# A pre-norm attention and mixture-of-experts block: the last batch taken through all experts unrouted

## The chip, the cores and the metric

The kernel runs on one core of a Trainium2 chip. The metric is the device time of one execution in microseconds (us), lower is better. The engines are TensorE (PE in the profile; its weight loads are PEld), VectorE (DVE), ScalarE (ACT), GpSimd (POOL) and the DMA queues; SP is the engine that only issues transfers.

## The reference, cut to what matters

```python
x = x + attention(layernorm(x))              # 8 batches x 512 tokens x 128, 16 heads, causal
h = layernorm(x)
shared = down(silu(gate(h)) * up(h))         # 128 -> 256 -> 128, every token
probs = sigmoid(h @ router_w.T + bias)       # 8 experts
scores, indices = top_k(probs, 2)
scores = scores / scores.sum(-1)
w = zeros(tokens, 8); w[token, indices] += scores
combined = einsum('tei,eih,te->th', silu(gate_e(h)) * up_e(h), down_e, w)   # all 8 experts
x = x + shared + combined
```

An expert that a token did not pick has weight zero in `w`, so an expert may be run on all tokens of a batch, or only on those that picked it.

## The kernel before

The 4,096 tokens are 32 tiles of 128, four tiles to a batch. Everything is one program of *slots* `t`, written out by hand: each engine runs through the slots in order, and semaphores tie the engines together. Slots 0 to 127 are the 128 (batch, head) units of attention, finished ten slots later. From slot `FFN_AT` = 138 (L448) each slot is one *unit* `u = t - 138` of the feed-forward work. This text says "unit u" for that slot.

A unit is 128 intermediate rows x 512 tokens (a *whole* unit: one half of the intermediate size over one batch), or two slot tiles of 128 routed rows through both halves of one expert (a *quad* unit). Either way TensorE makes gate and up in split precision (three products, L1164 to L1166) and four slots later the down products (L1202 to L1204). Between them ScalarE takes the silu (L1358), VectorE multiplies gate and up (L1639), ScalarE rounds to 16 bits (L1363), VectorE takes the rest (L1642). `up` of unit u (L1168) waits until L1639 of unit u-3 is done (`DEEP`), `down` of unit u (L1218) until L1642 of unit u is done.

**Routing.** The batches form *parts* (`SPLITS`, L35): tiles 0 to 11, 12 to 23, 24 to 31. For each part VectorE finds both best experts of every token (`send_rows`, seven stages at slots from `SORT_LATE`), TensorE counts and ranks the choices ("count" L1132, "rank" L1142), VectorE turns that into a place in an expert-sorted buffer ("place" L1600, and "expert", which tells TensorE the expert of each slot tile). GpSimd sends each token's row twice, with indirect DMAs (L969), two per tile; SP transposes the sorted rows back in (L892, in order, waiting for all sends of a part); the units run; ScalarE copies each quad's result out of PSUM (L1353) and issues its store (L1367). When all of a part's results are stored, GpSimd fetches two rows per token (L978, two indirect DMAs per tile, in order; `FETCH_AT` L597 plans the first one three slots after the part's last down products), and VectorE adds them to `x_sb` with their weights (L1610, `combine`). Shared batches need none of this: VectorE adds the PSUM bank to `x_sb` (L1634). At the end SP stores the batches to `out` in the order 0 to 7, each once its shared part and its eight routed rows per four tiles are added.

**The order** (`ORDER`, L549): part 0 in 19 units, part 1 in 19, part 2 in 15, then eight shared batches in 16 units: 69 units.

**The last batch** (7) leaves attention only after unit 0. Its chain runs between the units at the steps of `LAST_STEPS` (L455): the softmax sums are gathered and inverted ("rinv"), spread by a product on TensorE ("spread" L1108), projected ("proj" L1102), normalised on VectorE ("stats" to "norm"), transposed on TensorE ("late" L1113), turned into router logits ("logits" L1124), and ScalarE takes the exponential ("exp" L1286, together with batch 6's). Exp and silu lie in different tables of ScalarE. TensorE's parts of this chain stand in its program at a fixed slot: if their input is late, TensorE waits there. They share one PSUM bank in turn (`T_USES`), and up to the last of them the down products have a single bank as well (`job_bank`, L592).

Of the kernel before, what the change touches and what calls it, by code (L numbers as in the profile page):

```python
# [14 lines left out]
P = 128  # L15
# [19 lines left out]
SPLITS = ((0, 12), (12, 24), (24, 32))  # L35
PARTS = len(SPLITS)
CHUNK = P // E
# [417 lines left out]
LAST_STEPS = {"gather": 1, "rinv": 2, "spread": 3, "mult": NEVER, "proj": 4, "stats": 4, "aggr": 4, "newton0": 5, "newton1": 5, "newton2": 5, "norm": 5, "late": 6, "late_copy": 7, "logits": 8, "exp": 9, "split": 10}  # L455
PART_STEPS = {"sort": 18, "weigh": 22, "count": 23, "rank": 27, "place": 27, "expert": 30, "send": 28}
LAST_PART_STEPS = {"sort": 9, "weigh": 10, "count": 11, "rank": 12, "place": 12, "expert": 13, "send": 13}
SORT_LATE = ((0, 0, 0, 1, 2, 3, 4), (0, 0, 0, 0, 1, 1, 1))


def step_at(name, b):

    if (name, b) == ("logits", B - 2):
        return step_at("rinv", b) - STEPS["rinv"] + LATE_LOGITS
    return PV_AT + H - GROUP + 2 + H * b + (STEPS if b < B - 1 else LAST_STEPS)[name]


def part_step_at(name, g):

    b = SPLITS[g][1] // TB - 1  # L470
    return step_at("rinv", b) - (STEPS if b < B - 1 else LAST_STEPS)["rinv"] + (PART_STEPS if b < B - 1 else LAST_PART_STEPS)[name]


def sort_at(k, g):

    return part_step_at("sort", g) + SORT_LATE[g == PARTS - 1][k]

# [11 lines left out]
def part_at(name, t):  # L489

    return next((g for g in range(PARTS) if part_step_at(name, g) == t), None)


def sorts_at(t):

    return [(g, k) for g in range(PARTS) for k in range(SORTS) if sort_at(k, g) == t]

# [51 lines left out]
ORDER = ("part", 0), ("part", 1), ("part", 2), ("shared", 8)  # L549
SHARED_ORDER = (6, 5, 0, 7, 1, 2, 3, 4)  # L550
# [9 lines left out]
class Unit:  # L560

    def __init__(self, batch, half, quad, a, n, job):
        self.batch, self.half, self.quad, self.a, self.n, self.job = batch, half, quad, a, n, job
        self.shared = quad is None
        self.width = N if self.shared else n * WIDE
        self.finishes = half == 1 if self.shared else True
        self.first_of_job = half == 0 if self.shared else a == 0
        self.last_of_job = half == 1 if self.shared else a + n == quad.n
# [3 lines left out]
for kind, n in ORDER:  # L572
    if kind == "shared":
        for _ in range(n):
            b = SHARED_ORDER[sum(1 for job in jobs if job[0] == "shared")]
            for half in range(2):
                units.append(Unit(b, half, None, 0, 0, len(jobs)))
            jobs.append(("shared", b))
    else:
        part_begins.append(len(units))  # L580
        for first in range(0, SLOT_TILES[n], 4):
            quad = Quad(len(quads), n, first, min(4, SLOT_TILES[n] - first))
            quads.append(quad)
            for a in range(0, quad.n, 2):
                units.append(Unit(None, None, quad, a, 2, len(jobs)))
# [75 lines left out]
def fetches_at(t):  # L661

    return [(next(g for g, (t0, t1) in enumerate(SPLITS) if t0 <= i // 2 < t1), i // 2, i % 2) for i in range(2 * TILES) if FETCH_SLOT[i] == t]


def taken_after(b):

    return SHARED_ORDER.index(b) + 1


def added_at(b):

    return FFN_AT + LATE + 1 + next(u for u, unit in enumerate(units) if unit.shared and unit.batch == b and unit.finishes)
# [8 lines left out]
def combined_first(b):  # L682

    i = (b + 1) * TB - 1
    return i < SPLITS[-1][0] and rows_at(i) < added_at(b) - 1


def combined_at(i):

    if i >= SPLITS[-1][0]:  # L690
        return None
# [4 lines left out]
COMBINED = [combined_at(i) for i in range(SPLITS[-1][0])]  # L696
assert COMBINED == sorted(COMBINED) and COMBINED[-1] < SLOTS
# [1006 lines left out]
```

## Time and profile before

| | |
|---|---|
| median of three runs | 681.65 us (678.76 to 684.01) |
| the profiled execution | 678.4 us, span of its instructions 676.6 us |
| TensorE busy | 629.7 us, 93% |
| VectorE busy | 539.0 us, 80% |
| ScalarE busy | 458.7 us, 68% |
| GpSimd busy | 304.8 us, 45% |
| indirect DMAs on GpSimd | 64 sends, 64 fetches |

Busy shares are means over stages with different limits. Matmuls overlap each other, so TensorE's rate is read from the distance between starts, or between the silu of one unit and the next, and not from the duration of one. "The span" starts at the profile's first instruction; all times below count from there.

### The profile page before, as it was taken

The numbers are of one execution on the slowest core, as the hardware profiler recorded it, in microseconds if no ns is written. First come the engines' busy times: TensorE is split into PE (matmuls) and PEld (weight loads), VectorE is DVE, ScalarE is ACT, GpSimd is POOL, SyncE is SP. The second block draws the span as 40 slices with busy tenths as digits, with TensorE's granted clock in tenths as the row PEclk, the third lists the DMA queues.
The fourth block names the chain that finished last, engine by engine and source line by source line (L and its number), as shares of the span: only waits on it lengthen the run. The fifth ranks groups of instructions, "written<-read, shape, count | busy, mean of one in ns | idle before, by whom it ended". The sixth has DMA issues, their size and how long they took to land.

```text
span 676.6 us, 16427 instructions
## 1 busy us (share of the span) xinstructions
PE 629.7 (93%) x5432; PEld 401.0 (59%) x5432; DVE 539.0 (80%) x1903; ACT 458.7 (68%) x816; POOL 304.8 (45%) x511
## 2 busy tenths in 40 slices
PE   7488999999999999999899999999999779999992
PEld 7255555555554555555455555555557669999662
DVE  5799877788779778889887987887837677778895
ACT  3376777667766777876667786677686547777760
POOL 4394632224224222422347842242357527775773
PEclk9699999999999999999999999999999879999996
DMA  9200444532112221211123111021154429996424
GB/s 256 77 1 1 134 118 141 155 110 79 34 36 64 49 68 41 71 53 49 48 87 111 56 53 53 18 56 30 46 125 128 119 79 192 170 187 142 119 68 136
DMA packets 102768, 60.24 MB, mean 89 GB/s; under 512 B 44568, under 2 KB 94640, under 8 KB 102688
## 3 DMA queue, kind: packets, MB, share of 16 engines
q1 hardware_dynamic: 66144, 28.22, 17.6%
q10 hardware_dynamic: 32336, 22.29, 11.2%
q0 software_dynamic: 4208, 8.69, 5.3%
q8 instruction: 47, 0.77, 0.5%
q14 instruction: 33, 0.27, 0.1%
HBM read 19.62 MB, written 30.77 MB: 74 GB/s over the span
## 4 chain that ended last, share of the span: by engine, by line
PE 70%; DVE 10%; POOL 7%; issue 4%; ACT 2%; DMA 0%; POOLq 0%; ACTq 0%; DVEq 0%
PE bank L1075 9%; PE bank L1058 9%; PE bank L1037 9%; PE bank L1060 9%; PE bank L1059 9%; POOL p_sb L978 6%; PE bank L998 4%; PE bank L999 4%; PE bank L1000 4%; DVE junk L1455 3%; PE bank L1164 3%; PE bank L1166 3%; PE bank L1165 3%; DVE ql L1427 2%; ACT p_sb L1327 1%
## 5 line engine op out<-in xcount | busy, mean ns | idle before, releaser
L1327 ACT ACTIVATE p_sb<-bank,inv_scale 128x512 f32<-128x512 f32 (+1 forms) x384 | 222.2, 614 | 43.8 <-PE bank L1060 36.9
L1455 DVE CUSTOM_DVE_ANT_0 junk<-bank,causal 128x512 bf16<-128x512 f32 (+3 forms) x512 | 222.1, 483 | 29.1 <-PE bank L1037 28.3
L931 POOL TENSOR_SCALAR_AFFINE_SELECT p_sb<-p_sb 128x384 f32<-128x384 f32 x128 | 66.9, 523 | 280.2 <-ACT p_sb L1327 280.1
L1059 PE MATMUL bank<-ql,ah 128*128 128x512 f16 (+3 forms) x512 | 153.1, 299 | 0.0
L1060 PE MATMUL bank<-qh,al 128*128 128x512 f16 (+3 forms) x512 | 152.7, 299 | 0.0
L1058 PE MATMUL bank<-qh,ah 128*128 128x512 f16 (+3 forms) x512 | 146.9, 300 | 0.3 <-ACT p_sb L1327 0.3
L1037 PE MATMUL bank<-ah,qh 128*128 128x512 f16 (+3 forms) x512 | 130.1, 301 | 1.2 <-DVE low L1455 1.2
L1427 DVE TENSOR_TENSOR ql<-bank,qh 128x512 f16<-128x512 f32 x128 | 88.3, 690 | 43.1 <-ACT qh L1292 41.6
L1292 ACT ACTIVATE qh<-bank 128x512 f16<-128x512 f32 x128 | 76.4, 597 | 35.0 <-PE bank L1000 34.2
L969 POOL DMA_INDIRECT xs_dram<-rows,place x64 | 65.2, 1019 | 35.4 <-issue 16.3
L1358 ACT ACTIVATE ah<-bank,inv_gate 128x512 f32<-128x512 f32 x69 | 47.5, 688 | 49.0 <-PE bank L1166 47.9
L1639 DVE SCALAR_TENSOR_TENSOR al<-bank,gu_scale,ah 128x512 f32<-128x512 f32 x69 | 51.5, 747 | 33.9 <-ACT ah L1358 32.4
L978 POOL DMA_INDIRECT p_sb<-ys_dram,place x64 | 65.2, 1018 | 23.3 <-issue 19.2
L1075 PE MATMUL bank<-p_sb,v_sb 128*9 128x512 f32 (+3 forms) x1024 | 74.9, 433 | 0.3 <-POOL p_sb L933 0.3
L1058 PEld LDWEIGHTS bank<-qh,ah 128*128 128x128 f16 x512 | 50.1, 98 | 38.5 <-issue 6.9
L1037 PEld LDWEIGHTS bank<-ah,qh 128*128 128x128 f16 x512 | 50.2, 98 | 35.4 <-issue 2.8
L1060 PEld LDWEIGHTS bank<-qh,al 128*128 128x128 f16 x512 | 50.1, 98 | 24.9
L1059 PEld LDWEIGHTS bank<-ql,ah 128*128 128x128 f16 x512 | 50.1, 98 | 20.5
L998 PE MATMUL bank<-ah,mh 128*128 128x512 f16 x128 | 49.3, 385 | 12.5 <-PEq L234 6.9
L1164 PE MATMUL bank<-mh,wh 128*128 128x256 f16 x212 | 59.2, 279 | 0.2 <-issue 0.2
L1165 PE MATMUL bank<-ml,wh 128*128 128x256 f16 x212 | 59.1, 279 | 0.0
L1166 PE MATMUL bank<-mh,wl 128*128 128x256 f16 x212 | 59.0, 278 | 0.0
(246 smaller groups left out, 1121.2 us busy)
## 6 DMA issues: line engine op xcount, KB each, us to landing
o_dram<-oT ACTq DMA_DIRECT2D x32, 256.0 KB, 2.0
ys_dram<-ql ACTq DMA_DIRECT2D x25, 256.0 KB, 4.0
xs_dram<-causal ACTq DMA_DIRECT2D x6, 832.0 KB, 4.7
wst<-in_Wkqv SPq DMA_DIRECT2D x8, 264.0 KB, 4.9
x_sb<-in_x SPq DMA_DIRECT2D x8, 256.0 KB, 5.7
out<-x_sb SPq DMA_DIRECT2D x8, 256.0 KB, 2.5
o_all<-o_dram SPq DMA_DIRECT2D x7, 256.0 KB
r_all<-r_dram SPq DMA_DIRECT2D x7, 256.0 KB, 3.2
```

The lines of the kernel that those rows point to most:

```text
L978: nc.gpsimd.indirect_dma_start(out=yg(i)[:, k, :], out_offset=None, in_=m.ys_dram[g], in_offset=bass.IndirectOffsetOnAxis(ap=place[:, k, i ...
L1037: last = nc.tensor.matmul(m.psum[M_BANK[k]][:, at:at + w], qh[:, u % RING, i * P:(i + 1) * P], m.ah[:, seg(b, N, w)], start=True, stop=True)
L1058: nc.tensor.matmul(bank, m.ah[:, keys], qh[:, s, c * P:N], start=True, stop=False)
L1059: nc.tensor.matmul(bank, m.ah[:, keys], ql[:, s, c * P:N], start=False, stop=False)
L1060: last = nc.tensor.matmul(bank, m.al[:, keys], qh[:, s, c * P:N], start=False, stop=True)
L1075: last = nc.tensor.matmul(m.psum[O_BANK][32 * j:32 * j + V1, c * P:N], m.v_sb[:, v // H * TB + c, v % H, :], p_sb[v % P_RING][:, P_AT[c]:P ...
L1164: nc.tensor.matmul(out, hi, x_h, start=True, stop=False)
L1165: nc.tensor.matmul(out, hi, x_l, start=False, stop=False)
L1166: return nc.tensor.matmul(out, lo, x_h, start=False, stop=True)
L1327: nc.scalar.activation(p_sb[v % P_RING][:, S_AT[k]:S_AT[k] + S_WIDTH[k]], m.psum[S_BANK[k]][:, 0:S_WIDTH[k]], ACT.Exp, scale=m.inv_scale[: ...
L1427: nc.vector.tensor_tensor(ql[:, t % RING, :], m.psum[Q_BANK][:, :], qh[:, t % RING, :], ALU.subtract).then_inc(ql_ready, 1)
L1455: last = nc.vector.tensor_tensor_reduce(out=junk[:, S_AT[k] + at:S_AT[k] + at + w], in0=m.psum[M_BANK[k]][:, at:at + w], in1=m.causal[:, N ...
```

## The change

Tiles 28 to 31, the last batch, are not routed any more. There are two parts, of four batches (16 tiles, 23 units) and three (12 tiles, 19 units). Batch 7 goes whole through each of the eight experts (16 *dense* units), and VectorE adds each expert's result with a per-token weight `mixed`, which is zero for experts not picked: four operations per expert, one per tile. The order is part 0, dense, part 1, shared batches 0 to 7: 74 units. Part 1 now contains batch 6, so that its sort, count, rank and sends come after unit 5; the chain of the last batch is spread over more slots; batch 6's exponential is taken by itself, right after its logits at unit 3. The routed rows of part 1 are added after the last slots.

```diff
-SPLITS = ((0, 12), (12, 24), (24, 32))
+SPLITS = ((0, 16), (16, 28))
+ROUTED = SPLITS[-1][1]
+SORTED = SPLITS + ((ROUTED, TILES),)
+EX_BATCHES = 4
...
-LAST_STEPS = {"gather": 1, "rinv": 2, "spread": 3, "mult": NEVER, "proj": 4, "stats": 4, "aggr": 4, "newton0": 5, "newton1": 5, "newton2": 5, "norm": 5, "late": 6, "late_copy": 7, "logits": 8, "exp": 9, "split": 10}
-PART_STEPS = {"sort": 18, "weigh": 22, "count": 23, "rank": 27, "place": 27, "expert": 30, "send": 28}
-LAST_PART_STEPS = {"sort": 9, "weigh": 10, "count": 11, "rank": 12, "place": 12, "expert": 13, "send": 13}
-SORT_LATE = ((0, 0, 0, 1, 2, 3, 4), (0, 0, 0, 0, 1, 1, 1))
+LAST_STEPS = {"gather": 1, "rinv": 2, "spread": 4, "mult": NEVER, "proj": 7, "stats": 8, "aggr": 9, "newton0": 10, "newton1": 10, "newton2": 11, "norm": 11, "late": 13, "late_copy": 14, "logits": 16, "exp": 17, "split": NEVER}
+PART_STEPS = ({"sort": 18, "weigh": 22, "count": 23, "rank": 27, "place": 27, "expert": 30, "send": 28},
+              {"sort": 18, "weigh": 30, "count": 22, "rank": 24, "place": 25, "expert": 26, "send": 26},
+              {"sort": 18, "weigh": 20, "mix": 21})
+SORT_LATE = (0, 0, 0, 1, 2, 3, 4), (0, 0, 1, 1, 2, 2, 3), (0, 0, 0, 0, 1, 1, 1)
...
-ORDER = ("part", 0), ("part", 1), ("part", 2), ("shared", 8)
-SHARED_ORDER = (6, 5, 0, 7, 1, 2, 3, 4)
+ORDER = ("part", 0), ("dense", B - 1), ("part", 1), ("shared", tuple(range(B)))
...
             for b in range(B):
-                sp.wait_ge(out_ready, (b + 1) * TB)
+                if b < B - 1:
+                    sp.wait_ge(out_ready, (b + 1) * TB)
                 sp.wait_ge(y_taken, taken_after(b))
...
                 if late_at("exp", t):
-                    for b in (B - 2, B - 1):
-                        act.wait_ge(t_taken, T_TURN["logits", b] + 1)
-                        nc.scalar.activation(ex[:, seg(b, TB), :], lg[:, b % 2, :, :], ACT.Exp, scale=-1.0).then_inc(ex_ready, 1)
+                    act.wait_ge(t_taken, T_TURN["logits", B - 1] + 1)
+                    nc.scalar.activation(ex[:, seg((B - 1) % EX_BATCHES, TB), :], lg[:, (B - 1) % 2, :, :], ACT.Exp, scale=-1.0).then_inc(ex_ready, 1)
...
-                for b in range(B - 2):
+                for b in range(B - 1):
                     if step_at("logits", b) == t:
...
+                if part_at("mix", t) is not None:
+                    for k in range(2):
+                        last = nc.vector.tensor_tensor(sel[:, k, 0:TB, :], sel[:, k, 0:TB, :], weight[:, k, ROUTED:TILES].unsqueeze(2).to_broadcast([P, TB, E]), ALU.mult)
+                    c.link(last)
+                    nc.vector.tensor_tensor(mixed[:, :, :], sel[:, 0, 0:TB, :], sel[:, 1, 0:TB, :], ALU.add).then_inc(mixed_ready, 1)
...
-                    nc.vector.scalar_tensor_tensor(out=x, in0=m.psum[YB[job_bank[unit.job]]][:, :], scalar=m.inv_down[:, :], in1=x, op0=ALU.mult, op1=ALU.add).then_inc(y_taken, 1)
+                    if unit.expert == E:
+                        nc.vector.scalar_tensor_tensor(out=x, in0=y[:, :], scalar=m.inv_down[:, :], in1=x, op0=ALU.mult, op1=ALU.add).then_inc(y_taken, 1)
+                    else:
+                        for r in range(TB):
+                            last = nc.vector.scalar_tensor_tensor(out=m.x_sb[:, b * TB + r, :], in0=y[:, seg(r, D)], scalar=mixed[:, r, unit.expert:unit.expert + 1], in1=m.x_sb[:, b * TB + r, :], op0=ALU.mult, op1=ALU.add)
+                        last.then_inc(y_taken, 1)
...
-            for i in range(SPLITS[-1][0], TILES):
-                combine(i)
+            for i in range(ROUTED):
+                if COMBINED[i] >= SLOTS:
+                    combine(i)
```

What stands elsewhere in the diff follows from this: the planners count jobs instead of shared batches, and `ex` keeps four batches instead of all, so that the exponentials of batches 4 to 7 wait until part 0 has used its own.

## Rows read from the trace of the kernel before

**Rows 1.** The page: the span in 40 equal slices, busy tenths and granted clock.
```profile
PE   7488999999999999999899999999999779999992
...
POOL 4394632224224222422347842242357527775773
PEclk9699999999999999999999999999999879999996
```

**Rows 2.** The chain that ended last, its end: start, us, what.
```profile
666.71 3.33 DMA p_sb<-ys_dram,place
...
670.07 1.93 DVE x_sb L1610 x7
672.00 0.26 DVEq L806
```

**Rows 3.** Timeline of GpSimd: first fetch of part 1, last fetch of all.
```profile
614.65 1.00 POOL L978 DMA_INDIRECT p_sb<-ys_dram,place  x1 [4.15 <-PE bank L1166]
...
666.71 0.95 POOL L978 DMA_INDIRECT p_sb<-ys_dram,place  x1 [0.30 <-issue]
```

**Rows 4.** Timeline of ScalarE: silu (L1358), tables, store issues (ACTq).
```profile
514.88 0.69 ACT L1358 ACTIVATE ah<-bank,inv_gate 128x512 f32<-128x512 f32 x1
...
538.48 1.28 ACT L1286 ACT_TABLE_LOAD   x1
539.77 0.35 ACT L1286 ACTIVATE ex<-lg 128x32 f32<-128x32 f32 x2
...
558.42 0.69 ACT L1358 ACTIVATE ah<-bank,inv_gate 128x512 f32<-128x512 f32 x1 [0.77 <-PE bank L1166]
...
610.34 0.42 ACTq L1367 DMA_DIRECT2D ys_dram<-ql  x1
...
628.07 0.69 ACT L1358 ACTIVATE ah<-bank,inv_gate 128x512 f32<-128x512 f32 x1 [0.29 <-PE bank L1166]
...
639.41 0.37 ACTq L1367 DMA_DIRECT2D ys_dram<-ql  x1
```

**Rows 5.** Groups on TensorE after 520 us: busy, mean ns, idle before and releaser.
```profile
L1113 PE MATMUL bank<-ident,hn 128*128 128x128 f32 x4 | 1.1, 425 | 3.4 <-DVE hn L1540 3.4
...
L1132 PE MATMUL bank<-ones,picked 128*64 128x128 f16 x1 | 0.3, 283 | 3.3 <-DVE picked L1569 3.3
```

**Rows 6.** Stretches: busy of PE, PEld, DVE, ACT, POOL, clock, DMA, GB/s.
```profile
551.00:560.00 9.00, 9.00 (x83) 7.54 (x82) 7.07 (x24) 4.59 (x8) 1.91 (x2) 0.76 0.30 74
560.00:628.00 68.00, 67.82 (x823) 63.00 (x821) 52.48 (x94) 49.48 (x87) 49.35 (x49) 1.00 0.90 175
```

**Rows 7.** Timeline of VectorE: work of units, a part's sort, the late chain.
```profile
477.35 0.20 DVE L1552 TENSOR_SCALAR ex<-ex 128x96 f32<-128x96 f32 x1
...
479.25 0.25 DVE L1563 TENSOR_REDUCE top<-eq 128x12 f32<-128x96 f32 x1
...
501.45 0.30 DVE L1411 COPY ranks<-bank 128x136 f32<-128x136 f32 x1 [0.20 <-PE bank L1146]
...
504.17 0.18 DVE L1600 CAST place<-slot 128x24 int32<-128x24 f32 x1
...
512.63 0.20 DVE L1603 TENSOR_TENSOR passed<-first_slot,tile_start 3x56 f32<-3x56 f32 x1
...
513.54 0.73 DVE L1639 SCALAR_TENSOR_TENSOR al<-bank,gu_scale,ah 128x512 f32<-128x512 f32 x1
...
514.79 0.73 DVE L1639 SCALAR_TENSOR_TENSOR al<-bank,gu_scale,ah 128x512 f32<-128x512 f32 x1
...
518.85 0.54 DVE L1514 RECIPROCAL rinv<-sums 128x64 f32<-128x64 f32 x1
...
525.51 0.87 DVE L1523 BATCH_NORM_STATS2 bn<-x_sb 128x6 f32<-128x128 f32 x4
...
527.44 0.16 DVE L111 TENSOR_TENSOR var<-var,rstd 128x4 f32<-128x4 f32 x1
...
528.90 0.16 DVE L116 SCALAR_TENSOR_TENSOR tmp<-rstd,var 128x4 f32<-128x4 f32 x1
...
530.50 1.11 DVE L1540 TENSOR_SCALAR hn<-x_sb,stats,rstd 128x128 f32<-128x128 f32 x4
...
666.15 0.75 DVE L1634 SCALAR_TENSOR_TENSOR x_sb<-bank,inv_down,x_sb 128x512 f32<-128x512 f32 x1 [1.59 <-PE bank L1204]
```

More of the change, by code:

```diff
@@ L489, in part_at @@
 def part_at(name, t):
-    return next((g for g in range(PARTS) if part_step_at(name, g) == t), None)
+    return next((g for g in range(len(SORTED)) if part_step_at(name, g) == t), None)
 def sorts_at(t):
-    return [(g, k) for g in range(PARTS) for k in range(SORTS) if sort_at(k, g) == t]
+    return [(g, k) for g in range(len(SORTED)) for k in range(SORTS) if sort_at(k, g) == t]
 def group_at(t, at):
@@ L560, with __init__ @@
 class Unit:
[L562 to L568, printed above, removed]
+    def __init__(self, batch, expert, half, quad, a, n, job):
+        self.batch, self.expert, self.half, self.quad, self.a, self.n, self.job = batch, expert, half, quad, a, n, job
+        self.whole = quad is None
+        self.width = N if self.whole else n * WIDE
+        self.finishes = half == 1 if self.whole else True
+        self.last_of_job = half == 1 if self.whole else a + n == quad.n
 quads, units, jobs, part_begins, part_ends = [], [], [], [], []
 for kind, n in ORDER:
-    if kind == "shared":
-        for _ in range(n):
-            b = SHARED_ORDER[sum(1 for job in jobs if job[0] == "shared")]
+    if kind != "part":
+        for b, e in ([(b, E) for b in n] if kind == "shared" else [(n, e) for e in range(E)]):
             for half in range(2):
-                units.append(Unit(b, half, None, 0, 0, len(jobs)))
-            jobs.append(("shared", b))
+                units.append(Unit(b, e, half, None, 0, 0, len(jobs)))
+            jobs.append((kind, (b, e)))
     else:
@@ L584 @@
             for a in range(0, quad.n, 2):
-                units.append(Unit(None, None, quad, a, 2, len(jobs)))
+                units.append(Unit(None, None, None, quad, a, 2, len(jobs)))
             jobs.append(("quad", quad.q))
@@ L661, in fetches_at, with taken_by @@
 def fetches_at(t):
-    return [(next(g for g, (t0, t1) in enumerate(SPLITS) if t0 <= i // 2 < t1), i // 2, i % 2) for i in range(2 * TILES) if FETCH_SLOT[i] == t]
+    return [(next(g for g, (t0, t1) in enumerate(SPLITS) if t0 <= i // 2 < t1), i // 2, i % 2) for i in range(2 * ROUTED) if FETCH_SLOT[i] == t]
 def taken_after(b):
-    return SHARED_ORDER.index(b) + 1
+    return taken_by(jobs.index(("shared", (b, E))))
+def taken_by(job):
+    return sum(1 for kind, _ in jobs[:job + 1] if kind != "quad")
 def added_at(b):
-    return FFN_AT + LATE + 1 + next(u for u, unit in enumerate(units) if unit.shared and unit.batch == b and unit.finishes)
+    return FFN_AT + LATE + 1 + next(u for u, unit in enumerate(units) if unit.expert == E and unit.batch == b and unit.finishes)
 def rows_at(i):
@@ L1177, in up @@
                     pe.wait_ge(gu_ready, u - DEEP + 1)
-                if unit.shared:
+                if unit.whole:
                     if unit.half == 0 and unit.batch < B - 1:
@@ L1183, in up @@
                     for kind, bank in ((0, GB), (1, UB)):
-                        at = E * EW + kind * I + unit.half * P
+                        at = unit.expert * EW + kind * I + unit.half * P
                         last = three(m.psum[bank[u % DEEP]], 0, wh[:, at:at + P], wl[:, at:at + P], xh[:, seg(unit.batch, N)], xl[:, seg(unit.batch, N)])
@@ L1212, in bank_free @@
                         pe.wait_ge(t_taken, len(T_USES))
-                elif jobs[last][0] == "shared":
-                    pe.wait_ge(y_taken, taken_after(jobs[last][1]))
+                elif jobs[last][0] != "quad":
+                    pe.wait_ge(y_taken, taken_by(last))
                 else:
@@ L1221, in down @@
                 bank = m.psum[YB[job_bank[unit.job]]]
-                if unit.shared:
+                if unit.whole:
                     bank_free(unit.job)
```

54 lines of the change are left out of this document (30 added, 24 removed).

## The prediction, made before the change was run

> **What bounds the kernel now.** I read the page's slices first. TensorE is at 9 tenths from the start of attention to the end, except in two dips in the last quarter and in the last slice [rows 1]. Attention is TensorE-bound, and the change puts no TensorE work there and takes only a count and a rank out of it (some 0.3 us each); I leave its end where it is. So I read the feed-forward units, from 505 us on.
>
> The silu rows give a clock for the units: unit 4 at 514.88, unit 17 at 558.42, unit 52 (the last routed one) at 628.07 [rows 4]. From 17 to 52 a unit takes 69.65 / 35 = 1.99 us, and TensorE is busy 67.82 of 68 us at full clock [rows 6]: TensorE-bound. From 4 to 17 a unit takes 43.54 / 13 = 3.35 us: 17.7 us more than 13 x 1.99. The groups say why: TensorE waited 3.4 us for the normalised last batch and 3.3 us for the choices of part 2 [rows 5], and afterwards ran at a granted clock of 0.76 for 9 us [rows 6], a mix of 2.4 and 1.2 GHz that costs 0.24 x 9 = 2.2 us.
>
> The end is another matter. The chain of waits ends not on TensorE but on GpSimd's fetches, one landing (3.33 us) and the last batch's additions [rows 2]. From 614.65 to 666.71 GpSimd issued 40 fetches back to back, (666.71 - 614.65) / 39 = 1.335 us each [rows 3]; the span ends 676.6 - 666.71 = 9.9 us after the last one was issued. TensorE's last slice is nearly empty. The end of the kernel is: when the last part's results are stored, plus its number of fetches times 1.335 us, plus 9.9 us.
>
> **The change part by part.**
>
> *Units.* 69 become 74. A dense unit has the products of a shared one, as many columns as a quad unit; I take 1.99 us for both. Five units add 10.0 us ahead of the end.
>
> *What leaves.* Part 2's sort, count, rank, its 16 sends and 16 fetches. The sends were covered by units. The fetches were not: they were the last 16 of the 40 in the queue, 21.4 us.
>
> *What moves.* Part 1 becomes batches 4 to 6. Its sort, count, rank, place and 24 sends move from slots 127 to 153 to units 5 to 28, past the gather of the last batch on GpSimd's queue and past nothing else that is late. 24 sends at some 1.33 us (the nearest row is the fetch, rows 3) are 32 us behind the place; part 1 starts 16 dense units (32 us) after part 0 ends, SP's transposes have that cover, and I cost the sends at nothing. Without the cover they would cost some 15 us, since the sends would end about when unit 29 does, and part 1 would stand at unit 23. Eight more sends in attention lie beside TensorE; GpSimd is under half busy there [rows 1].
>
> *The late chain, units 4 to 17.* This is the part that the change wants to hide, and I think it hides little, because VectorE is now the longer queue.
>
> Batch 6's exponential at unit 3 needs two table loads of 1.28 us and the operation, some 2.8 us of ScalarE [rows 4]. Silu of unit 4 goes from 514.9 to about 517.4, and VectorE's product of unit 4 starts at about 518.0. Below: nothing, if TensorE's lead over VectorE of up to three units hides it; above: 2.8 us. I take it as a delay of VectorE only. The Trainium skill, page "ScalarE: Activation LUTs", section "What ACT_TABLE_LOAD costs", adds a drain of about 1.38 us to each switch, 2.66 us in all. The trace disagrees: the operation at 539.77 stands right behind the load that began at 538.48 [rows 4]. By the page the pair would cost 5.3 us and the sum would be up to 2.5 us higher; I go by the rows.
>
> From 518.0 VectorE must do, before TensorE's count at unit 9: five units at 1.25 us (514.79 - 513.54, rows 7) = 6.3; "rinv", its masking and the product with the spread inverses, 0.6 + 0.6 + 0.6 = 1.8, from a row of 0.54 and two 512-wide operations bounded by 0.73; the sort of 12 tiles, six operations in 479.50 - 477.35 = 2.15 and eight more at 0.28, 4.4 [rows 7]. Together 12.5: the choices are known at 530.5. TensorE reaches the count after five ups and six downs (5 x 1.31 + 6 x 0.66 = 10.5, a unit's 1.99 split by columns 2 to 1), the spread (0.9) and a short wait for it (0.7): 514.7 + 12.1 = 526.8. **TensorE waits 3.8 us at the count.**
>
> From 530.5 to the normalised batch 7 VectorE must do: six units, 7.5; count's copy 0.3; the projection's sum 0.6; statistics to seed 527.6 - 525.5 = 2.1; rank and place 504.35 - 501.45 = 2.9; the Newton steps 530.5 - 528.9 = 1.6; the experts 513.54 - 512.63 = 0.9; the normalising 1.0 [rows 7]. That is 16.9, and two waits for silu of units 10 and 11, which TensorE makes only after the count, some 1.9: 549.3. TensorE meanwhile has the count, projection and rank (1.6) and units 10 to 16, 13.9: done at 546.1. **It waits 3.2 us again**, before the transposes. After both waits of before the clock fell [rows 6]; I charge 2.2 us once more for each, half of which disappears in the next wait: ready at 551 to 552. Transposes 1.1, then up of unit 17: silu of unit 17 at **555.0**. Bounds: 540.8 if nothing of this is felt (514.9 + 13 x 1.99), 558.4 as before.
>
> *Units 17 to 57.* 40 x 1.99 = 79.6. Batch 7's logits and second pair of tables at units 19 and 20: 1.0 (between 0 and 2.8). In the dense stretch VectorE has per pair 2 x 1.25 plus four additions out of PSUM, which no row shows: at least 0.28 each (1.93 / 7, rows 2, same size from SBUF), at most 0.73 (four times as wide from PSUM, rows 7). At 0.30, the near end, that is 3.7 of the pair's 3.98 us: hidden. At 0.73 it would be 5.4, 11 us over eight experts. Mixing the weights, three small operations of 0.15 to 0.3, falls into units that have 0.7 us of VectorE free. So silu of unit 57, the last routed one, is at 555.0 + 79.6 + 1.0 = **635.6**; before, the last routed one was at 628.1.
>
> *The tail.* From the last routed silu to the last store issue 639.41 - 628.07 = 11.3; from such an issue to the first fetch 614.65 - 610.34 = 4.3 [rows 3, 4]. The same order of work follows, so the first of part 1's fetches is at 635.6 + 15.6 = 651.2, on a queue that has been empty for a while. 23 x 1.335 = 30.7: the last at 681.9. Then 9.9 as before, and 0.5 because batch 7's store is now queued behind batch 6's: **692.3**. TensorE is done long before: before, its 16 shared units took 666.15 - 628.07 = 38 us with the additions beside them [rows 4, 7], so by about 674 at the latest. The eight shared batches cover the fetches' length, but not the 15.6 us until they may start.
>
> The profiled execution took 678.4 for a span of 676.6, so 692.3 + 1.8 = 694.1: **694 us**, 2.3% above that execution. The median of the runs shown, 681.65, lies 0.5% above it; on that basis it would be 697.
>
> **The rivals.**
>
> *The late chain is hidden after all* (not slower). Place: the count at unit 9 and the transposes at unit 16. If VectorE delivers the choices by 526.8 and batch 7 in time, unit 57's silu is at 514.9 + 53 x 1.99 = 620.4, and with 56.7 behind it and 1.8 outside the span the time is 678.9: no change. It decides from a VectorE queue 4 us shorter than my sum. For it: the normalising moves from step 5 to 11, the exponential from 9 to 17, and part 2's count and rank are gone. Against it: all the work of part 1's sort has come into the same units, and 12.5 us of serial rows stand against 8.8 of time.
>
> *The tail is covered as well* (faster). If fetches ran beside the shared batches to their end, TensorE would end last: 620.4 + 38.1, 0.8 for the last sum, 4.3 from the last addition to the end (676.6 - 672.3, rows 2): 663.6 + 1.8 = 665.4. It needs the hidden chain, and fetches at under 1 us; against it 39 intervals of 1.335.
>
> *VectorE bounds the dense stretch* (slower still). From 0.37 us for an addition out of PSUM a pair exceeds 3.98 us; at 0.5 it is 4.5, 4.2 us over eight experts: 698; at 0.73, 705.
>
> *Half of the chain is hidden*: unit 17 at about 548, 687.
>
> **How the numbers follow.** Forecast 0.60; hidden chain 0.16; covered tail 0.07; dense bound 0.10; half hidden 0.07. A measurement of this kernel can tell about 1% from no change, here 671.6 to 685.2. Faster is the covered tail, 0.07; within 1% the hidden chain and the lowest of the half hidden, 0.18; slower the rest, 0.75. The range reaches from the hidden chain, 679, to between the two dense prices, 702.
>
> **What would show it right or wrong.** Right: TensorE idle at the count for VectorE's picks and at the transposes for the normalised batch, about 3 to 4 us each; silu of unit 57 near 636; the first part-1 fetch some 15 us later, 24 fetches in a row while TensorE has stopped, and TensorE idle for about 20 us at the end against 10 before; the chain again ending on GpSimd. Wrong: a chain ending on TensorE or VectorE's shared sums, or a silu of unit 17 near 541, or dense units visibly longer than 2 us.

## The result, and the profile after

| | before | after |
|---|---|---|
| median of the timed runs | 680.91 us (10 runs, 677.42 to 684.01) | 695.65 us (10 runs, 693.21 to 698.80) |
| the profiled execution | 678.4 us, span 676.6 us | 695.9 us, span 693.9 us |
| ratio, 95% interval | | 1.0221 [1.0197, 1.0246] |

The three runs of before that were shown ahead of the forecast are among these ten. The change costs 2.2%; the forecast was 694 us, 2.3% above the profiled execution of before. In the new kernel the lines have other numbers: gate and up L1174 to L1176, down L1212 to L1214, count L1142, late transposes L1123; silu L1367, rounding L1372, the copies of a quad's result L1362; the product of gate and up L1664, the rest L1667, the addition of routed rows (`combine`) L1626; send L979, fetch L988. In the kernels of the experiments the same statements stand up to nine lines further down; the copy of e8 is L1299. A q behind an engine's name (DVEq) is its sequencer.

The page's slices of after, a fortieth of the span each (17.3 us):

```profile
PE   7479999999999999999999999999997889999980
...
POOL 4293542124233223222423357873420366771273
PEclk9799999999999999999999999999999999999995
```

TensorE's last slice is empty where it held 2 tenths [rows 1], and GpSimd has a hole of two slices before its last stretch of work. The end of the chain of waits (start, us, what):

```profile
683.96 2.50 DMA p_sb<-ys_dram,place
686.49 1.93 DVE x_sb L1626 x7
688.42 0.26 DVEq L815
```

It is the chain of [rows 2], 17 us later: a fetch, its landing, the additions. GpSimd's timeline, first and last fetch of part 1 and the longest one:

```profile
652.71 0.94 POOL L988 DMA_INDIRECT p_sb<-ys_dram,place  x1 [26.13 <-PE bank L1176]
...
675.94 2.71 POOL L988 DMA_INDIRECT p_sb<-ys_dram,place  x1 [0.30 <-issue]
...
683.96 0.95 POOL L988 DMA_INDIRECT p_sb<-ys_dram,place  x1 [0.31 <-issue]
```

Before, GpSimd fetched without a pause from 614.65 to 666.71 [rows 3]; now it idles 26.13 us until part 1's results are there, and then has 24 fetches left. TensorE's last matmul begins at 673.67, 20 us before the end of the span. ScalarE's timeline, silu of units 3, 4, 17 and 57 and the tables around batch 6's exponential:

```profile
515.28 0.69 ACT L1367 ACTIVATE ah<-bank,inv_gate 128x512 f32<-128x512 f32 x1
...
516.50 1.28 ACT L1388 ACT_TABLE_LOAD   x1
517.79 0.23 ACT L1388 ACTIVATE ex<-lg 128x32 f32<-128x32 f32 x1
518.04 1.28 ACT L1367 ACT_TABLE_LOAD   x1
519.34 0.69 ACT L1367 ACTIVATE ah<-bank,inv_gate 128x512 f32<-128x512 f32 x1
...
556.63 0.69 ACT L1367 ACTIVATE ah<-bank,inv_gate 128x512 f32<-128x512 f32 x1 [2.46 <-PE bank L1176]
...
638.22 0.69 ACT L1367 ACTIVATE ah<-bank,inv_gate 128x512 f32<-128x512 f32 x1 [0.29 <-PE bank L1176]
```

The pair of loads with the operation takes 516.50 to 519.34, 2.84 us, and no time is lost between a load and the operation behind it. The waits of TensorE from 505 us on (us in total, times, longest):

```profile
PE bank L1212 <- ACT ql L1362: 6.0, 5, 2.4
PE bank L1142 <- DVE picked L1580: 2.4, 1, 2.4
PE bank L1212 <- DVE qh L1667: 0.7, 1, 0.7
```

and its stretches (length, busy of PE, PEld, DVE, ACT, POOL, then clock, DMA share, GB/s):

```profile
533.00:540.00 7.00, 6.89 (x65) 5.89 (x65) 3.35 (x7) 2.25 (x4) 0.00 (x0) 0.79 0.15 41
540.00:552.00 12.00, 9.31 (x106) 7.93 (x103) 11.21 (x47) 6.89 (x13) 4.01 (x4) 1.00 0.54 125
552.00:560.00 8.00, 7.40 (x65) 5.88 (x66) 5.91 (x15) 4.26 (x8) 6.16 (x7) 0.79 0.34 102
571.00:640.00 69.00, 69.00 (x746) 55.00 (x745) 64.53 (x145) 47.19 (x80) 40.50 (x40) 1.00 0.50 112
```

The 2.4 us at the count (until 532.77) and the longest of the waits at the down products each have a stretch at a granted clock of 0.79 behind them, as in [rows 6]; from 571 on TensorE has no gap to 640. That second wait is not the one that was forecast: it stands at the down products (L1212), for the copy that empties their only bank. TensorE's and ScalarE's timelines have it so (first the earlier wait for such a copy, behind the pair of loads; last the late transposes, which start without a wait):

```profile
522.37 0.23 PE L1212 MATMUL bank<-wh,qh 128*128 x1 [1.56 <-ACT ql L1362]
...
550.66 0.63 ACT L1372 ACTIVATE qh<-al 128x512 f16<-128x512 f32 x1 [1.97 <-DVE al L1664]
551.20 0.58 ACT L1362 ACTIVATE ql<-bank 128x512 f32<-128x512 f32 x1
...
552.02 0.23 PE L1212 MATMUL bank<-wh,qh 128*128 x1 [2.44 <-ACT ql L1362]
...
552.99 1.09 PE L1123 MATMUL bank<-ident,hn 128*128 128x128 f32 x4
```

ScalarE waited for VectorE's product (L1664), the copy stood behind that, and TensorE's down products waited for the copy. On VectorE's timeline the choices of part 1, the longest of its own waits between them, and the normalised batch 7 are

```profile
532.36 0.26 DVE L1580 TENSOR_TENSOR picked<-sel 128x96 f16<-128x96 f32 x1
...
536.68 0.75 DVE L1664 SCALAR_TENSOR_TENSOR al<-bank,gu_scale,ah 128x512 f32<-128x512 f32 x1 [2.61 <-ACT ah L1367]
...
551.73 1.12 DVE L1551 TENSOR_SCALAR hn<-x_sb,stats,rstd 128x128 f32<-128x128 f32 x4
```

### The profile page after: what moved, and what is told of

Read it like the earlier page. It is cut to its first block and busy times, and to the rows that moved or that the text cites. A ratio compares the mean times of both kernels' runs of the same rounds, so it can differ in the third digit from the quotient of the medians.

```text
span 693.9 us, 16318 instructions
## 1 busy us (share of the span) xinstructions
PE 638.5 (92%) x5452; PEld 399.1 (58%) x5452; DVE 548.0 (79%) x1921; ACT 464.0 (67%) x821; POOL 288.4 (42%) x495
## 5 line engine op out<-in xcount | busy, mean ns | idle before, releaser
L1466 DVE CUSTOM_DVE_ANT_0 junk<-bank,causal 128x512 bf16<-128x512 f32 (+3 forms) x512 | 222.2, 483 | 31.3 <-PE bank L1047 30.7
L1367 ACT ACTIVATE ah<-bank,inv_gate 128x512 f32<-128x512 f32 x74 | 50.8, 687 | 44.6 <-PE bank L1176 43.0
L1664 DVE SCALAR_TENSOR_TENSOR al<-bank,gu_scale,ah 128x512 f32<-128x512 f32 x74 | 55.4, 749 | 30.5 <-ACT ah L1367 29.5
L988 POOL DMA_INDIRECT p_sb<-ys_dram,place x56 | 58.3, 1040 | 45.7 <-PE bank L1176 26.1
L979 POOL DMA_INDIRECT xs_dram<-rows,place x56 | 56.1, 1002 | 47.5 <-DVE place L1616 30.4
L1008 PE MATMUL bank<-ah,mh 128*128 128x512 f16 x128 | 49.3, 385 | 12.2 <-PEq L238 7.0
L1212 PE MATMUL bank<-wh,qh 128*128 (+1 forms) x296 | 53.2, 220 | 6.8 <-ACT ql L1362 6.0
L1085 PEld LDWEIGHTS bank<-p_sb,v_sb 128*9 128x9 f32 x1024 | 25.0, 90 | 54.1 <-issue 46.3
L1213 PE MATMUL bank<-wh,qh 128*128 (+1 forms) x296 | 53.0, 219 | 0.0
```

Source lines behind the costliest of these rows:

```text
L988: nc.gpsimd.indirect_dma_start(out=yg(i)[:, k, :], out_offset=None, in_=m.ys_dram[g], in_offset=bass.IndirectOffsetOnAxis(ap=place[:, k, i ...
L1085: last = nc.tensor.matmul(m.psum[O_BANK][32 * j:32 * j + V1, c * P:N], m.v_sb[:, v // H * TB + c, v % H, :], p_sb[v % P_RING][:, P_AT[c]:P ...
L1212: nc.tensor.matmul(out, h_of(k), w_of(wh, k), start=(k == 0), stop=False)
L1213: nc.tensor.matmul(out, l_of(k), w_of(wh, k), start=False, stop=False)
L1466: last = nc.vector.tensor_tensor_reduce(out=junk[:, S_AT[k] + at:S_AT[k] + at + w], in0=m.psum[M_BANK[k]][:, at:at + w], in1=m.causal[:, N ...
```

## The experiments

Each ratio is against runs of the kernel before on the same chip; its median there was 678.00 us for the first four experiments, 681.63 for the next three, 679.76 and 679.18 for the last two groups. Distances are counted from the silu of unit 3, because the attention ahead of it does not end at one date: in these traces, with the same code up to there, the first silu lies between 507.0 and 510.0. e1 to e4 and e7 rest on two executions each, e6 on four, the others on six to twelve.

**e1: four experts ahead of part 1, four behind.**

```diff
-ORDER = ("part", 0), ("dense", B - 1), ("part", 1), ("shared", tuple(range(B)))
+ORDER = ("part", 0), ("dense", range(4)), ("part", 1), ("dense", range(4, E)), ("shared", tuple(range(B)))
```

(and the additions of the routed rows are kept in the order of their fetches)

> Four of batch 7's experts before part 1, four behind it; nothing else moves, 74 units as in the changed kernel. Theory (the end is part 1's store plus 24 fetches): part 1's last silu comes 8 units earlier, at about 638.2 - 15.7 = 622.5, the first of its fetches 14.5 later at 637, the last 31 later at 668, the span ends 9.9 after that, 678; TensorE still ends at 674 and its last sum's store at about 679. Time about 681, some 14 below the changed kernel. Rival (the loss is the five more units and the late chain, the tail is incidental): no change, 695.

Measured: 686.53 us, 1.0119 [1.0065, 1.0174]. GpSimd's first and last fetch, the end of the chain, and the waits of TensorE that are new:

```profile
638.31 0.94 POOL L989 DMA_INDIRECT p_sb<-ys_dram,place  x1 [11.54 <-PE bank L1177]
...
669.88 0.96 POOL L989 DMA_INDIRECT p_sb<-ys_dram,place  x1 [0.30 <-issue]
```

```profile
675.91 0.66 DVE x_sb L1656
676.57 0.33 DVE x_sb L1627 x2
677.01 2.18 DVE x_sb L1627 x8
679.19 0.26 DVEq L816
```

```profile
PE bank L1175 <- DMA ml<-xs_dram: 2.3, 1, 2.3
```

The direction is the theory's, and the gain is smaller: the last fetch is issued 12.2 us earlier after unit 3 (156.5 us, 168.7 in the changed kernel), and the ratio falls by 1.0%. The fetches are beside work now, and what is last is the last shared batch's addition (L1656) and the combines behind it. The gain stops where TensorE's own 74 units end: its last product begins at 674.67. It pays 2.3 us as well for part 1's rows, which are not there yet when TensorE comes to them at unit 31.

**e2: all eight experts behind part 1.**

```diff
+ORDER = ("part", 0), ("part", 1), ("dense", range(E)), ("shared", tuple(range(B)))
```

(and, besides the order of the additions as in e1, a send waits for no unit of part 1)

> All eight experts of batch 7 behind part 1, so part 1 stands at unit 23 right behind part 0. Theory (the dense units are the cover of part 1's sends): the 24 sends end at about 579, landing and transposes about 7 more, unit 23 can't start before 586 where it stood at 570: TensorE waits about 15 us and ends at about 691, its last store about 5 later; the fetches, begun at about 638, are covered. Time about 698. Rival (the sends need no cover, the fetches alone decide): as with the half, about 681.

Measured: 701.37 us, 1.0338 [1.0283, 1.0394]. The waits of TensorE:

```profile
PE bank L1175 <- DMA ml<-xs_dram: 16.1, 1, 16.1
```

The theory held. The last send begins at 576.68, 61.6 us after unit 3 (64.7 in the changed kernel), TensorE is at part 1 at unit 23 and stands for 16.1 us. Here part 1's fetches (644.08 to 677.40) are covered, the last shared sum (695.16) ends the chain, and the sends are not covered. With the units of the last batch ahead of part 1 they cover the sends, behind it the fetches. The forecast's 15 us for the lost cover was the right size.

**e3: without the first pair of table loads.** Batch 6's exponential is replaced by a scaled copy, which needs no table.

```diff
-... ACT.Exp, scale=-1.0)
+... ACT.Copy if b == B - 2 else ACT.Exp, scale=-1.0 / 64.0 if b == B - 2 else -1.0)
```

> Batch 6's exponential is left out: its place takes a scaled copy, which needs no change of table, so that one of the two pairs of table loads is gone; batch 6's routing weights are then others. Theory (VectorE is the longer queue from unit 4 on, and the pair delays it): silu of unit 17 comes 2 to 2.8 us earlier counted from silu of unit 3 (41.4 us in the changed kernel), and so does the end: about 693. Rival (the pair is hidden behind TensorE's lead): 41.4 and 695.5.

Measured: 691.36 us, 1.0191 [1.0143, 1.0238]. Silu of units 3, 4 and 17:

```profile
513.36 0.69 ACT L1367 ACTIVATE ah<-bank,inv_gate 128x512 f32<-128x512 f32 x1
515.76 0.67 ACT L1367 ACTIVATE ah<-bank,inv_gate 128x512 f32<-128x512 f32 x1
...
551.69 0.69 ACT L1367 ACTIVATE ah<-bank,inv_gate 128x512 f32<-128x512 f32 x1 [0.80 <-PE bank L1176]
```

The theory held in the trace: unit 4 comes 2.40 us after unit 3 instead of 4.06, and unit 17 38.33 instead of 41.35: the pair costs 1.7 us where it stands and 3.0 us by the time the late chain is over. The wait of 1.56 us for the copy is gone (4.4 us in four pieces are left of 6.0 in five). The time alone would not tell this run from the changed kernel: their intervals overlap.

**e4: the late steps later.** Only the slots move: count from unit 9 to 13, projection from 10 to 11, rank from 11 to 15, late transposes from 16 to 18.

```diff
+LAST_STEPS = {... "spread": 5, ... "proj": 8, "stats": 9, "aggr": 10, "newton0": 11, ... "late": 15, "late_copy": 16, "logits": 18, "exp": 19, ...}
+              {"sort": 19, "weigh": 33, "count": 26, "rank": 28, "place": 29, "expert": 30, "send": 30},
```

> Only steps of the late chain and of part 1's and batch 7's sort are moved: TensorE's count from unit 9 to 13, rank 11 to 15, projection 10 to 11, transposes 16 to 18, logits 19 to 21; part 1's places three units later; no work is added or removed. Theory (TensorE loses time by standing at fixed slots before VectorE is there, and VectorE then waits for TensorE in turn, 11.7 us of it idle): silu of unit 23 comes about 5 us earlier counted from silu of unit 3 (55.8 us in the changed kernel), time about 690. Rival (VectorE's work alone fills these units): within 1 us of the changed kernel.

Measured: 688.13 us, 1.0143 [1.0082, 1.0204]. The theory held: unit 23 stands 49.2 us after unit 3 instead of 55.8. The wait at the count is gone from the view of waits, the ones for the bank's copy stay (5.1 us in four pieces), and the granted clock is 1.00 from 505 to 660, so the two stretches at 0.79 are gone as well. So 6.6 us of after are a matter of where TensorE meets VectorE's results, the clock's share among them. The interval touches that of the changed kernel; the distances in the trace carry this reading.

**e5, e6, e7: both causes together.** e7 changes only the order of the late chain (part 1's sort, rank, place and sends ahead of batch 7's projection and normalising; the diff below, cut); e5 adds the split of four and four experts; e6 is e4 with six experts ahead and two behind.

```diff
-LAST_STEPS = {... "rinv": 2, "spread": 4, ... "proj": 7, "stats": 8, ... "norm": 11, "late": 13, "late_copy": 14, "logits": 16, "exp": 17, ...}
+LAST_STEPS = {... "rinv": 4, "spread": 7, ... "proj": 10, "stats": 11, ... "norm": 13, "late": 16, "late_copy": 17, "logits": 19, "exp": 20, ...}
-              {"sort": 18, "weigh": 30, "count": 22, "rank": 24, "place": 25, "expert": 26, "send": 26},
+              {"sort": 17, "weigh": 33, "count": 22, "rank": 25, "place": 26, "expert": 27, "send": 26},
```

> Edit: four of the last batch's experts ahead of part 1 and four behind it, and the late chain in another order: part 1's sort, count, rank, place and sends first, the last batch's projection, normalising and logits after them. Theory (the kernel's end is the date of part 1's silu plus the fetch queue; the sends must be done when part 1 begins, at unit 31; the late chain is VectorE's queue): the 24 sends end some 4 to 8 us earlier than the 580 of the changed kernel, TensorE meets no wait for part 1's rows, the last routed silu falls to about 614, the fetches run from about 629 to 660 beside the shared units, and the last thing to end is no more the queue but TensorE and the additions of the shared batches: 672 to 680 in all, under the changed kernel by 16 to 24 and at or under the kernel before. Rival (VectorE is the bound of the late units whatever their order, so that unit 17 stands where it stood, and the end goes with VectorE's additions as it did with four experts ahead alone): 684 to 688.

> Edit: the later steps of the run with moved steps, and six experts ahead of part 1, two behind it. Theory: four units fewer ahead of the fetches (4 x 1.99 = 8 us) on top of the moved steps; sends end at about 580, part 1 begins at unit 35, at about 586 or later, so TensorE does not wait for its rows; last routed silu at about 621.5, first fetch at 636, last at 667, span 677, time 679: no difference from the kernel before. Rival (gains do not add, because the shared units and the additions beside the fetches end last): 683 to 686.

> Edit: the late chain's order alone (part 1's sort and sends first, the last batch's normalising after them), all eight experts ahead of part 1 as in the changed kernel. It parts the two edits of the run with early sort and split experts. Theory: the two waits of TensorE at the count and at the down products shrink or go, unit 23 comes 4 to 7 us earlier than in the changed kernel, and the end, still the fetch queue, follows by as much: 688 to 691. Rival (the waits only move to the later transposes, which now stand behind more of VectorE's work): 694 to 697.

Measured: e5 680.71 us, 0.9998 [0.9965, 1.0031]; e6 686.15, 1.0101 [1.0024, 1.0177]; e7 688.84, 1.0125 [1.0045, 1.0205].

e7: unit 23 is 50.7 us after unit 3 instead of 55.8, and the time follows: its theory held (with an interval that touches the changed kernel's). e5 has lost the whole 2.2%, but lies just above the 672 to 680 us that its theory gave. Its last send begins at 575.46, earlier than 579.97 as expected, and TensorE still waits 2.0 us at unit 31: it comes there earlier too, 67.9 us after unit 3 instead of 71.6. e6 missed its theory of 679 us and lies at the upper end of its rival, 683 to 686. TensorE waits 2.0 us for part 1's rows where the expectation had no wait: the last send begins at 582.69 instead of 580. Its four executions are 682.92, 683.40, 688.89 and 689.74 us, the profiled one the second, so the trace shows only the faster pair; what made the other two longer is open.

**e8, e9, e10: what holds the late units.** On e5: e8 lets ScalarE copy a quad's bank right after the silu of the same slot; e9 takes the gates of batches 6 and 7 through tanh (batch 7's activation, which the cut leaves out, likewise); e10 is both.

```diff
...
+                copy_result(u - LATE, True)
                 if unit := unit_at(v := u - 1):
                     act.wait_ge(gu_ready, v + 1)
```

```diff
-... ACT.Exp, scale=-1.0)
+... ACT.Tanh if b == B - 2 else ACT.Exp, scale=0.5 if b == B - 2 else -1.0)
...
+                            c.link(nc.vector.tensor_scalar(p_[:, T_EXP:T, :], x[:, T_EXP:T, :], 0.5, 0.5, ALU.mult, ALU.add))
```

> Edit on the run with early sort and split experts: while the down products of the quads have one bank only, ScalarE copies a quad's finished bank right after the silu of the same step, ahead of the high half of the product, instead of one step later. Theory (TensorE's waits of 4.0 us in front of the down products are for that copy, which stands in ScalarE's queue behind an operation that waits for VectorE): those waits shrink to under 1.5 us, and unit 17 comes 1.5 to 3 us earlier after unit 3 than the 34.8 us there. The end is TensorE's work and follows: 677 to 679. Rival (VectorE is the longer queue in these units, and the time only moves from this wait to another one for its products): unit 17 at the same 34.8 us and 680 to 681.

> Edit on the run with early sort and split experts: the gates of batches 6 and 7 are taken as 0.5 + 0.5 tanh(l / 2) instead of 1 / (1 + exp(-l)). Theory (each exponential among the silus costs two table loads that stop ScalarE, and through it VectorE and TensorE, 3.0 us for the first of them by the run without it): if tanh stands in the table set that silu has loaded, no table load is left after the first silu, the silus 3 and 4 lie under 2 us apart, sends end about 3 us earlier than 575.5, the wait of 2.0 us for part 1's rows is gone, and the time is 676 to 678. Rival (tanh has a table set of its own: the loads stay): 680 to 681.

> Edit: the early copies and the tanh together. Theory (both losses lie in the same late units in front of TensorE, which bounds the whole stretch to the end now): they add in part, unit 17 some 30 to 32 us after unit 3 instead of 34.8, the end 674 to 677, under the kernel before by some 0.7%. Rival (the end is bound by VectorE, busy 19 to 20 of 20 us from 630 to 670, whatever its beginning): 679 to 681, no difference.

Measured: e8 681.98 us, 1.0032 [1.0007, 1.0056]; e9 679.43, 1.0017 [0.9995, 1.0039]; e10 682.00, 1.0034 [1.0017, 1.0052]. By the medians the theories of e8 and e10 fell, and of e9's only the part on the table loads held. The waits of TensorE in e8:

```profile
PE bank L1175 <- DMA ml<-xs_dram: 3.6, 1, 3.6
PE bank L1143 <- DVE picked L1585: 2.1, 1, 2.1
PE bank L1213 <- DVE qh L1672: 1.2, 2, 1.0
PE bank L1213 <- ACT ql L1299: 1.0, 1, 1.0
```

The wait for the copy falls from 4.0 us to 1.0, and the ones for the choices and for the rows rise from 0.5 to 2.1 and from 2.0 to 3.6. The count begins 15.6 us after unit 3 in both, and unit 17 stays at 34.8. Up to there the copy was only the place at which TensorE met VectorE's queue. Behind it e8 is ahead, unit 23 at 49.6 us where e5 has 50.7, but the last send begins no earlier (60.0 us, 59.5 in e5), so TensorE stands for the rows, and there the granted clock falls. The stretch 570 to 590 of e5, e8 and e9 (columns as above):

```profile
570.00:590.00 20.00, 17.51 (x181) 12.98 (x180) 18.93 (x53) 11.91 (x22) 13.04 (x13) 1.00 0.56 125
570.00:590.00 20.00, 15.66 (x129) 10.67 (x128) 15.24 (x42) 8.32 (x15) 11.82 (x11) 0.83 0.48 116
570.00:590.00 20.00, 17.04 (x179) 13.84 (x178) 15.97 (x41) 9.45 (x16) 11.96 (x11) 0.91 0.63 129
```

Unit 31 is 69.7 us after unit 3 in e8, 67.9 in e5. The profiled execution of e8 (684.13 us) is one of its slowest: two of the nine, with a granted clock of 0.988 over the span against 0.981 here, took 677.79 and 678.33 us, which is what its theory said; the other seven, at 0.981 to 0.983, took 681.19 to 684.55. That the two kept the clock at the wait for the rows would explain it, but no trace of them shows it. e10 is alike: its wait for the rows is 4.4 us, the clock 0.83, and unit 17 comes 34.5 us after unit 3, later than in e9 without the early copies (33.1).

In e9 ScalarE's timeline has one table load, ahead of the first silu, and none after it (silu of unit 3, tanh, silu of unit 4):

```profile
506.37 1.28 ACT L1368 ACT_TABLE_LOAD   x1
...
513.65 0.69 ACT L1368 ACTIVATE ah<-bank,inv_gate 128x512 f32<-128x512 f32 x1
...
515.91 0.23 ACT L1389 ACTIVATE ex<-lg 128x32 f32<-128x32 f32 x1 [1.06 <-DVE lg L1411]
516.05 0.67 ACT L1368 ACTIVATE ah<-bank,inv_gate 128x512 f32<-128x512 f32 x1
```

Silu of unit 4 follows right behind the tanh, 2.40 us after unit 3, where the theory had under 2: the tanh itself waits 1.06 us for the logits. Unit 17 comes 33.1 us after unit 3, 1.7 earlier, but the first send only 27.9 after it instead of 29.6, and the wait for part 1's rows grows from 2.0 to 3.0 us, with a granted clock of 0.91 in the 20 us around it: what the late units gain, TensorE loses at unit 31, where the last send decides. The Trainium skill, page "ScalarE: Activation LUTs", section "Table sets: the hidden batching unit", advises to order activations by their set; the trace agrees in so far as tanh between two silus needs no load here, and each exponential in e5 needs two.

**e11 and e12: the sends.** On e9: e11 has five experts ahead of part 1 and three behind; e12 has four and four, and part 1's rank, place and sends one unit earlier, batch 7's reciprocals and spread two later, its projection and statistics one later.

```diff
+ORDER = ("part", 0), ("dense", range(5)), ("part", 1), ("dense", range(5, E)), ("shared", tuple(range(B)))
```

```diff
-LAST_STEPS = {... "rinv": 4, "spread": 7, ... "proj": 10, "stats": 11, ...}
+LAST_STEPS = {... "rinv": 6, "spread": 9, ... "proj": 11, "stats": 12, ...}
-              {... "count": 22, "rank": 25, "place": 26, "expert": 27, "send": 26},
+              {... "count": 22, "rank": 24, "place": 25, "expert": 26, "send": 25},
```

> Edit on the run with tanh: five experts ahead of part 1, three behind it. Theory (the late units are now shorter than the sends behind them: TensorE waited 3.0 us for part 1's rows at unit 31 and its clock was 0.91 for 20 us after it): two more covering units take that wait and the clock loss away, some 4 to 5 us; the fetches begin at about the same date, 631 to 633 in that run's time, since part 1 ends at the same date, and end near 663; the span is 672 to 674, the time some 0.4 to 0.6% under the run with tanh, and 0.3 to 0.5% under the kernel before: at the edge of what can be told. Rival (the stretch behind is bound by VectorE's additions, 20.0 of 20 us busy from 630 to 650, so that what TensorE gains in the middle is lost there): no gain over the run with tanh, 1.000 to 1.003 of the kernel before.

> Edit on the run with tanh: the rank and place of part 1 one unit earlier, the last batch's reciprocals and spread two units later; four experts stay ahead of part 1. Theory: the first send starts 1.5 to 3 us earlier than 27.9 us after silu 3, the last one ends as much earlier, and the wait of 3.0 us at unit 31 shrinks to 0.5 to 1.5; 0.2 to 0.5% under the run with tanh. Rival (VectorE's queue ahead of the place stays as long as it was, since it only changes its order): the first send stays at 27 to 28 us after silu 3, and nothing is gained.

Measured: e11 678.05 us, 0.9972 [0.9950, 0.9994]; e12 674.96 us, 0.9935 [0.9910, 0.9959], under the kernel before. Both theories held, and e12's gain is larger than expected. Its first and last send on GpSimd, and its waits of TensorE:

```profile
536.93 1.06 POOL L980 DMA_INDIRECT xs_dram<-rows,place  x1 [22.84 <-DVE place L1621]
...
566.79 0.96 POOL L980 DMA_INDIRECT xs_dram<-rows,place  x1 [0.30 <-issue]
```

```profile
PE bank L1213 <- ACT ql L1363: 1.2, 2, 0.7
PE bank L1175 <- DMA ml<-xs_dram: 1.2, 1, 1.2
PE bank L1213 <- DVE qh L1672: 1.0, 1, 1.0
```

The first send is 23.9 us after unit 3 (27.9 in e9), 3.4 us are left in these three waits, and the clock is 1.00 from 505 to 650. In e11 the wait for the rows is gone altogether, at the price of two more units ahead of the fetches: they run from 631.15 to 662.42, no earlier to speak of than in e9 (631.93 to 663.50), as its theory had it; in e12 they run from 625.96 to 657.30. The chain of e12 ends on VectorE:

```profile
663.33 0.66 DVE x_sb L1660
...
664.43 2.18 DVE x_sb L1631 x8
```

These are the last shared batch's addition and the last routed rows; VectorE is busy 10.00 of 10 us from 650 to 660, and TensorE, busy without a gap from 590 to 660, begins its last product at 662.71, after the last fetch.

## Why the prediction was right, step by step

*The units and the tail: right, closer than the terms deserve.* The end of the new kernel is part 1's last silu, the way to its first fetch, the queue, and the way from the last fetch to the end. Forecast and profile: silu of unit 57 635.6 and 638.22; to the first fetch 15.6 and 14.49; 23 intervals 30.7 and 31.25 (1.36 us each, one of them 2.71 long); to the end 10.4 and 9.94. The sum of the last three is 56.7 and 55.7. The 2.6 us at unit 57 are, for 2.0, this execution's attention: its first silu is at 509.29 and before it was at 507.28, which is no more than the experiments' traces differ among themselves (507.0 to 510.0). The rest of the sum: late chain -0.4, second pair of tables +1.6, the other units -0.6, tail -1.0. That the span came out 1.6 us from the forecast is in part such a balance, and so luck.

*The second pair of tables: within its bounds, under-sized.* The way from unit 17 to unit 23 takes 14.49 us, 2.6 more than 6 x 1.99; the forecast put 1.0, between 0 and 2.8. ScalarE's pair lies in these units (562.67 to 565.99), and TensorE waits 1.2 us for a copy behind it. The 34 units from 23 to 57 take 67.1 us, 1.97 each.

*The table pair: right in size, in part for another reason.* Silu of unit 4 was forecast 2.5 us later; it came 4.06 us after unit 3 instead of the 1.6 of before, 2.4 us later. Of this the loads make 1.7: without them, in e3, the silu still comes 2.40 us after unit 3, because ScalarE waits for the logits that the operation ahead of it reads (1.06 us, as for the tanh in e9's line above). The forecast took the pair "as a delay of VectorE only", and that is wrong: TensorE lost 1.56 us to it at 522.37, at the bank whose copy stood behind it, and e3 has no such wait. At unit 17 the loads cost 3.0 us.

*The late chain: right as a sum, wrong in its second place.* Unit 17 at 556.63 less the 2.0 of this execution is 554.6, forecast 555.0. VectorE's dates came as counted, with the same 2.0 added: the choices were forecast for 532.5 and were there at 532.6; batch 7 normalised for 551.3, or 553 to 554 with the clock's loss, and was there at 552.9. TensorE's waits came elsewhere. The wait at the count was sized 3.8 us and measured 2.4, since TensorE had already lost 1.56 behind the tables. The step that failed is "It waits 3.2 us again": there was no idle time before the transposes. TensorE had met the same delay earlier, at the down products, whose only bank ScalarE empties in a queue behind operations that wait for VectorE: 0.26 us at 545.37 and 2.44 at 552.02. The forecast had that bank in no term. Together the four waits are 6.6 us, forecast 7.0. (The other two of the five pieces, 0.48 and 1.23, come after unit 17.) The sum came out because VectorE's dates were right and TensorE ends up waiting for them in one place or another; in e8, too, unit 17 stayed where it was with the copy moved. But VectorE was not busy all the time: from 518 to 553 it worked 28.0 of 35 us, and one of its waits, 2.61 us at 536.68, was for the silu of a unit that TensorE had made only after the count. The forecast had 1.9 us of such waits, the trace has 2.6 and 1.0. So the count of VectorE's work held for these slots alone: e4 does the same work with 6.6 us less. The clock's share, 2.2 us per wait, measured 0.21 x 7 = 1.5 and 0.21 x 8 = 1.7.

*The dense stretch: right, with little to spare.* It was costed as hidden, 3.7 us of VectorE in 3.98 of TensorE per pair. In 571:640 TensorE is busy 69.00 of 69.00 us and VectorE 64.53; a pair takes some 3.93 us. The addition out of PSUM, for which no row of before stood, takes 0.34 us, against the 0.30 taken; the rival in which VectorE bounds this stretch would have needed over 0.37.

*The sends: right.* Costed at nothing because of the cover, 15 us without it: e2 has 16.1.

*The rivals.* The hidden chain needed silu of unit 17 near 541; it came at 556.63, and e4 shows that some 6.6 us of it could have been hidden with other slots. The covered tail needed fetches at under 1 us; they took 1.36. But e1 and e5 show that the tail can be covered in another way, which lies outside the change and which the forecast did not consider: by putting a part of the last batch's experts between part 1 and the shared batches.

*Where the gain went.* The change takes 16 fetches out of the queue, and that saving is real: from first to last fetch the queue is 20.8 us shorter (31.25 us, 52.06 from [rows 3]). But all 16 dense units stand ahead of the last part, so the queue starts 38.1 us later, 14.49 us behind a silu at 638.22, and ends 17.25 us later. Then TensorE has too little left to do beside it: before, the last 11 us of the span were without TensorE's work, and after, 20. With the split, tanh and the early rank (e12) the queue is no longer waited for: its last fetch is issued at 657.30, while TensorE and VectorE still work on the shared batches. The five more units that the unrouted batch costs are then made up by the shorter late chain and the covered queue.

What stays open: how much of e12's 0.8% over e9 comes from the earlier sends and how much from the shorter way through the late units (unit 17 is 31.6 us after unit 3, 33.1 in e9); the two were not run apart. What clock the runs of e8 had at the wait for the rows is known for one of nine.

## What to carry to other kernels

A unit of work that needs nothing is cover, and it can cover only one thing: ahead of a part it hides the part's sends, behind it the part's results. Count both queues to the end before choosing its place, and split it if each needs some. Where an engine waits in several places for one slower engine, add up the slower engine's work and find its dates: moving one of the waits can just move the time to the next, as in e8 up to unit 17. It is another matter when the two engines wait for each other in turn: there, moving the fixed slots (e4, e7) brought unit 23 forward by 5 to 7 us with the same work. Look at the granted clock behind each wait that is left, for a gain ahead of it can be lost there (e9).

## What the runs showed of the hardware that was not expected

Tanh runs between two silus without a table load (e9 and e12: none after the first silu), where an exponential cost two of 1.28 us.

A send and a fetch of 128 rows cost GpSimd about the same: in e12 1.30 us apart in mean ((566.79 - 536.93) / 23) and 1.36 ((657.30 - 625.96) / 23). One fetch, at 675.94 above, took 2.71 us. The same one of the 56 took 2.71 to 2.72 us in e3, e4 and e7, the other traces in which the last fetch comes some 10 us after TensorE's end, and no fetch took over 1.74 us in the rest; why is not shown.
